# Attention's numerators as three rounded products of high and low parts

### What does this kernel compute?

```python
q = elu(qk[..., :c]) + 1.0
k = elu(qk[..., c:]) + 1.0
q_rope, k_rope = rope(q), rope(k)
z = 1.0 / (einsum('bhnd,bhmd->bhnm', qh, k_mean) + 1e-06)
kv = einsum('bhnd,bhne->bhde', k_rope, vh) * (1.0 / n)
attn = einsum('bhnd,bhde->bhne', q_rope, kv) * z
x = shortcut + (attn + lepe(v)) * act_res @ out_w + out_b
# later: second convolution, norm, fc1, gelu, fc2; and the ternary gated block
```

### Which lines change?

The masked, rotated sums are kept as a high part (`kve_hi`, a rounded copy) and a low part (`kve_lo`, a subtraction), both made by VectorE. GpSimd splits each tile of q in the same way: a copy into `q_hi`, then a subtraction into `q_lo`, which lies where `qa` lay. The numerators are then hi·hi, hi·lo and lo·hi in fp32r, three matmuls for each chunk, by the function `split_product` that the projections use. The splits of tiles 0 and 1 are at the start of step -3, that of tile i+3 follows the halo of tile i+2 in step i. `q_hi` shares its place with `pe_hi` (for tile 1 with `pm_hi`).

```diff
+COPIES = 3
...
-        kve = keep("kve", [P, BATCHES, KC, P])
+        kve_hi, kve_lo = (keep(n, [P, BATCHES, KC, P], F32R) for n in ("kve_hi", "kve_lo"))
...
+        q_hi = [place(f"q{i}_hi", [P, KC, TOK], at_, F32R) for i, at_ in enumerate((RA + 41216, RD + 57600))]
+        q_lo = place("q_lo", [P, NT, KC, TOK], RA, F32R)
...
+            def split_q(i):
+
+                pool.wait_ge(s["e_den"], i // NT + 1)
+                pool.wait_ge(s["q_in"], 16 * (i + 1))
+                if i == 1:
+                    for n in range(2):
+                        pool.wait_ge(s["q_saved"][n], slot_count(TILES - 2 + n))
+                else:
+                    pool.wait_ge(s["g_prod"], i)
+                high = q_hi[i == 1]
+                pool.tensor_copy(high[:], qa[:, i % NT]).then_inc(s["q_split"], 1)
+                pool.wait_ge(s["q_split"], 2 * i + 1)
+                pool.tensor_tensor(q_lo[:, i % NT], qa[:, i % NT], high[:].bitcast(F32), ALU.subtract) \
+                    .then_inc(s["q_split"], 1)
+
             for i in E_STEPS:
                 if valid(i + 2):
                     halo(i + 2, x1, "g_x1", 1, "x1_halo")
+                if i == E_STEPS[0]:
+                    split_q(0)
+                    split_q(1)
+                if i > E_STEPS[1] and valid(i + 3):
+                    split_q(i + 3)
...
             def copy_rotated(b, n):
                 e.wait_ge(s["e_rot"], 2 * b + n + 1)
-                e.tensor_copy((kvr[:], kve[:, b])[n], rotated).then_inc(s["e_copied"], 1)
+                e.tensor_copy((kvr[:], kve_hi[:, b])[n], rotated).then_inc(s["e_copied"], 1)
+                if n == 1:
+                    e.wait_ge(s["e_copied"], COPIES * b + 2)
+                    e.tensor_tensor(kve_lo[:, b], rotated, kve_hi[:, b].bitcast(F32), ALU.subtract) \
+                        .then_inc(s["e_copied"], 1)
...
             def denominators(b):
                 e.wait_ge(s["q_in"], 16 * NT * (b + 1))
-                e.wait_ge(s["e_copied"], 2 * BATCHES)
+                e.wait_ge(s["e_copied"], COPIES * BATCHES)
...
             def numerators(i):
                 e.wait_ge(s["f_z"], i + 1)
-                e.wait_ge(s["q_in"], 16 * (i + 1))
+                e.wait_ge(s["q_split"], 2 * (i + 1))
                 for k in range(KC):
-                    last = e.matmul(X[:, k, :], kve[:, i // NT, k, :], qa[:, i % NT, k, :], start=True, stop=True)
+                    last = split_product(e, X[:, k, :], lambda _: kve_hi[:, i // NT, k, :], lambda _: kve_lo[:, i // NT, k, :],
+                                         lambda _: q_hi[i == 1][:, k, :], lambda _: q_lo[:, i % NT, k, :], 1)
                 last.then_inc(s["f_num"], 1)
```

More of the change, by code:

```diff
@@ L229 @@
     "xg_in", "xg_hi", "x_split", "gate_mm", "up_mm", "silu_d", "gated", "u_hi", "u_lo", "h1_mm", "h1_gelu",
-    "down_mm", "out_sum", "y_in", "b_products",
+    "down_mm", "out_sum", "y_in", "b_products", "q_split",
     "out_stored", "checked", "bits_max", "bits_sum", "flag_set",
@@ L2301, in add_kv @@
                 e.wait_ge(s["d_vcopied"], i + 1)
-                e.wait_ge(s["e_copied"], 2 * (i // NT))
+                e.wait_ge(s["e_copied"], COPIES * (i // NT))
                 for n in range(SUB):
@@ L2312, in rotate_kv @@
                 e.wait_ge(s["e_masked"], b + 1)
-                e.wait_ge(s["e_copied"], 2 * b + n)
+                e.wait_ge(s["e_copied"], COPIES * b + n)
                 for k in range(KC):
```

### What does the profiler show before the change?

The page is one execution under the profiler, slowest core; times in us unless marked ns, Lnnn a source line. Parts: engine busy times, 40 slices in busy tenths (PEclk is TensorE's granted clock), DMA queues, the critical chain, the costliest instruction groups (busy, mean ns, idle before and its releaser), DMA issues.

```text
span 1033.3 us, 15807 instructions
## 1 busy us (share of the span) xinstructions
PE 997.0 (96%) x5972; PEld 867.5 (84%) x5972; DVE 744.8 (72%) x973; ACT 601.3 (58%) x875; POOL 195.6 (19%) x193
## 2 busy tenths in 40 slices
PE   3999999999999999999999999999999999999998
PEld 3778877788777787777788889989998999999998
DVE  6874689654547869988876586876878867776664
ACT  4788667667526365566555555555547554665444
POOL 3444246352603100000000131330300000000000
PEclk9999999999999999999999999999999999999999
DMA  8989715868696635534302773325493323222301
GB/s 318 409 247 368 235 50 184 304 201 249 208 347 204 209 135 207 183 102 163 123 21 82 261 269 102 103 82 184 173 380 140 123 82 123 82 86 85 116 22 43
DMA packets 63277, 180.99 MB, mean 175 GB/s; under 512 B 5040, under 2 KB 17840, under 8 KB 59568
## 3 DMA queue, kind: packets, MB, share of 16 engines
q1 hardware_dynamic: 63200, 179.95, 49.9%
HBM read 122.26 MB, written 66.06 MB: 182 GB/s over the span
## 4 chain that ended last, share of the span: by engine, by line
PE 73%; DVE 6%; issue 3%; ACT 2%; POOL 1%; DMA 0%; DVEq 0%; ACTq 0%
PE pr L2327 51%; PE pr L212 11%; PE pr L2505 6%; DVE x L1595 1%; PE pr L2457 1%; PE pr L205 1%; PE pr L2305 1%; DVE h_lo L1901 1%; PE pr L198 1%; DVE conv L1595 0%; PE pr L2450 0%; DMA h_s<-silu 0%; DVE st_h L1562 0%; ACT L1236 0%; ACT h_hi L1391 0%
## 5 line engine op out<-in xcount | busy, mean ns | idle before, releaser
L2327 PE MATMUL pr<-xp_hi,wb 128*128 128x256 f32 x1344 | 315.4, 281 | 0.2
L2327 PE MATMUL pr<-xp_lo,wb 128*128 128x256 f32 x1344 | 314.9, 279 | 0.0
L2327 PEld LDWEIGHTS pr<-xp_lo,wb 128*128 128x128 f32 x1344 | 254.1, 189 | 0.6
L2327 PEld LDWEIGHTS pr<-xp_hi,wb 128*128 128x128 f32 x1344 | 252.1, 188 | 2.4 <-issue 1.8
L2327 PE MATMUL pr<-u_hi,ring 128*128 128x512 f32 x256 | 102.6, 401 | 1.8 <-POOL u_lo L984 1.0
L2327 PE MATMUL pr<-u_lo,ring 128*128 128x512 f32 x256 | 100.1, 391 | 0.0
L1451 ACT CAST xp_hi<-tf 128x1024 fp32r<-128x1024 f32 x48 | 50.3, 1047 | 41.2 <-DVE tf L2040 17.0
L2052 DVE TENSOR_TENSOR xp_lo<-tf,xp_hi 128x1024 fp32r<-128x1024 f32 x48 | 60.3, 1256 | 12.5 <-ACT xp_hi L1451 12.4
L1391 ACT ACTIVATE hf<-pr,fb 128x512 f32<-128x512 f32 x64 | 44.2, 691 | 30.5 <-PE pr L212 21.3
L2327 PEld LDWEIGHTS pr<-u_hi,ring 128*128 128x128 f32 x256 | 48.1, 188 | 14.3 <-issue 3.2
L2327 PEld LDWEIGHTS pr<-u_lo,ring 128*128 128x128 f32 x256 | 48.2, 188 | 10.4 <-issue 0.7
(11 more groups left out here) (230 smaller groups left out, 2328.6 us busy)
## 6 DMA issues: line engine op xcount, KB each, us to landing
ring<-w_s SPq DMA_DIRECT2D x42, 512.0 KB, 7.4
uf<-h_s SPq DMA_DIRECT2D x16, 1024.0 KB, 5.1
wb<-s_s SPq DMA_DIRECT2D x8, 1024.0 KB, 9.4
wb<-w_s SPq DMA_DIRECT2D x6, 1024.0 KB, 11.2
vw<-v_s SPq DMA_DIRECT2D x8, 514.0 KB, 6.5
xt<-x SPq DMA_DIRECT2D x8, 512.0 KB, 6.7
xn_s<-xh SPq DMA_DIRECT2D x8, 512.0 KB, 8.4
stage<-w_gated SPq DMA_DIRECT2D x2, 2048.0 KB, 14.0
```

The source lines that it names most:

```text
L2327: return e.matmul(bank, w.bitcast(dt), v_.bitcast(dt), start=first, stop=last, skip_group_check=True)
```

### What were the times without the change?

| | |
|---|---|
| median of three runs | 1035.15 us (1033.93 to 1036.62) |
| profiled execution | 1035.08 us, span 1033.3 us |
| TensorE matmuls busy | 997.0 us (96%), 5972 instructions |
| VectorE busy | 744.8 us (72%) |
| ScalarE busy | 601.3 us (58%) |
| GpSimd busy | 195.6 us (19%), 193 instructions |
| granted TensorE clock | 0.998 |
| share of the chain of waits | PE 73%, DVE 6%, issue 3%, ACT 2%, POOL 1% |

### Faster or slower?

Slower: a run takes 0.74% more time than it did.

The changed kernel takes 1042.5 us (median; 1041.47 to 1045.27) against 1034.59 us before in the same comparison: ratio 1.0074, 95% interval 1.0058 to 1.0090, so about 7.7 us more.

A forecast was written before the change was run, and what follows sets the result against it. TensorE was taken to bound the attention stage where the change acts. The terms -2.8 to -3.6, +0.8 and +0.45 us were summed to about -2.2 us, giving 1032.9 us, range 1030.8 to 1034.8 us.

The forecast's parts named there:

- TensorE saves 0.35 us for a tile, or up to 0.45 us: Attention numerators: six rounded products replace four fp32 passes, 1.38 against 1.72 us a tile; 2.8 to 3.6 us less over eight.
- Two tiles' savings are absorbed where VectorE sets the pace: In one long stretch the chain runs through VectorE and ScalarE, so two tiles' savings, about 0.8 us, miss the end.
- The low part of the masked sums costs 0.4 to 0.5 us at the denominators: Denominators already wait for VectorE's copy, so the second batch's added subtraction is paid in full, 0.4 to 0.5 us.
- GpSimd's splits come in time and so cost nothing, unless they slow VectorE: Eight q splits of 5 us each on GpSimd, later ones ending some 4 us before the numerators: no cost unless VectorE slows.
- The strongest way to a slower kernel: A GpSimd split over 9 us or slowed VectorE: TensorE waits 1 us in six tiles, about 1039 us; chance of slower 0.08.

### Why was the prediction wrong?

The prediction said 1032.9 us, a gain of 0.2%, and the kernel takes 1042.5 us, a loss of 0.74%.

**The main cause.** The time is lost by GpSimd's splits of q, because they read SBUF while VectorE has instructions with two SBUF inputs to run, and one that starts beside such a GpSimd instruction ends only about 0.55 us after it. With the splits added to the kernel before, their results read by nothing and the numerators left in fp32, the kernel took 1047.01 us against 1035.29 us (ratio 1.0109, interval 1.0093 to 1.0126). With each split replaced by four memsets, 3.8 us in sum against 3.4 us for an undisturbed split but reading nothing, it took 1034.83 us (ratio 0.9999). In the changed kernel VectorE's subtraction for the low part of fc1's output (`h_lo`), 0.69 us before, takes up to 2.88 us. The Trainium skill, page "SBUF — State Buffer", section "Who interferes with whom", states this: "A DVE instruction with two SBUF inputs contends with a GpSimd instruction that reads SBUF, not with one that only writes it". The traces agree in both halves: up to 2877 ns beside the splits, at most 700 ns beside the memsets.

**TensorE saves 0.35 us for a tile, or up to 0.45 us, 2.8 to 3.6 us in all.** Right at 0.35 us. With the rounded products but without the splits, the distance between the numerators of two tiles fell from 28.94 to 28.57 and 28.59 us, by 0.27 to 0.43 us and 0.35 us on average over five such distances, and the kernel took 1032.19 us (ratio 0.9974, interval 0.9961 to 0.9986). Of that gain the profiles show 1.3 us ahead of the kernel's last part; the rest fell in that part, which the change does not touch and where the granted clock was 1.00 in place of 0.99. The tile savings of 2.8 us, less what the next two points take (0.65 and 0.46 us), leave 1.7 us. The forecast gain was 2.2 us; its own terms add up to 1.55 to 2.35 us, whose middle is 1.95 us.

**Two tiles' savings are absorbed where VectorE sets the pace, about 0.8 us.** Right: with the products alone these two distances went from 31.42 to 31.50 us and from 29.45 to 29.32 us, where a full saving would have been 0.35 us each. So 0.65 us was absorbed.

**The low part of the masked sums costs 0.4 to 0.5 us at the denominators.** Right: TensorE's wait there went from 0.61 to 1.07 us, now for the low part (`kve_lo`).

**GpSimd's splits come in time and so cost nothing, unless they slow VectorE.** The first half is right, and with room: a split took 3.5 to 4.4 us for the assumed 5, that of tile 6 ended 6.7 us before its numerators, and the one with the least room, that of tile 2, 3.2 us before. The conclusion drawn from it is the step that failed. It looked at when GpSimd's result is needed, and not at what GpSimd's reading does to the engine next to it. The clause "unless they slow VectorE" named the right mechanism and then put no term for it into the sum. The runs showed one of 10 to 11 us in its place: the changed kernel took 1042.5 us with the splits and 1032.19 us without them (10.3 us), and the splits alone cost 11.3 us. The profile of the kernel before already had such a hold-up: beside GpSimd's subtraction that started at 331.64 us, two convolution taps took 2.45 us, where four undisturbed ones take 2.93 us, and ended 0.54 us after it.

**The strongest way to a slower kernel: TensorE waits 1 us in each of six tiles, 1039 us, with a chance of slower of 0.08.** Right mechanism, too small and far too unlikely. In the last two tiles the distance grew by 1.2 and 1.3 us although the products had become 0.35 us shorter, so the hold-up cost some 1.6 us there. To tiles 3 and 4 the distance grew by 2.75 and 2.38 us, and to tile 5 by 2.17 us with a share of lower clock in it. The start of tile 0 moved by 1.55 us, of which 0.78 us is a wait for the held `z_parts`. Only the distances to tiles 1 and 2 shrank, by 0.33 and 0.43 us. It was not bad luck of timing: the splits of tiles 2 to 7 stand behind the halos, and each of the six ran beside `h_lo` subtractions or convolution taps of VectorE, all with two SBUF inputs.

**Why an instruction of VectorE moves TensorE at all.** The held `h_lo` does not feed the numerators. It keeps one of two buffers of fc1's gelu, ScalarE waits for it (14.8 us in all between 285 and 620 us, 6.3 us before), ScalarE's copy of the denominators stands behind those gelus, and the numerators cannot overwrite the bank before that copy is done. TensorE's wait for the copy is 1.2 to 1.8 us in the last four tiles, where before it was 0.2 us in a single one.

**Left open.** Which VectorE instructions are held is read from rows and was not tried by a run of its own. Of those with one large SBUF input the rows show both kinds: the reciprocal kept its 3.35 us with GpSimd reading beside it, while a TENSOR_SCALAR of 0.49 us took 1.02 us beside GpSimd's copy and 1.16 us beside memsets, which read nothing. With GpSimd's copy alone, and no subtraction, the kernel took 1036.24 us (interval of the ratio 0.9996 to 1.0018), so how the loss divides between the copy and the subtraction is known only roughly: most of it needs the subtraction. What the rounded products save by themselves is known only as 1.3 to 2.8 us, since the mean clock differs between executions.

### What carries over to other kernels?

Before work is moved to an idle GpSimd, list the VectorE instructions that will run beside it and mark those with two SBUF inputs; each that starts beside a GpSimd instruction which reads SBUF should be taken to end after it. Look for such a meeting in the profile of before, which has its price: here two convolution taps of 2.45 us. An instruction with one large input is not safe by that alone, as the TENSOR_SCALAR of 0.49 us shows that took 1.16 us beside memsets. Price that hold-up along VectorE's own readers, double buffers above all, and put the price into the sum even where GpSimd's result comes in good time. In the trace such a hold-up has no releaser: it is a longer duration of an instruction that nobody changed, and "issue" in the chain of waits.

### What did the runs show of the hardware?

- GpSimd's copy of 128x1024 took 1.04 us and its subtraction 2.39 us, and up to 1.58 and 2.73 us where a two-input instruction of VectorE was under way at their start. An `h_lo` that started 0.02 us ahead of the copy took its usual 0.69 us, and the copy 1.58 us; one that started 0.89 us into the subtraction took 2.39 us.
- In the changed kernel the seven single `z_parts` and `h_lo` instructions (512 elements a partition) that started beside a split took 0.78 to 2.77 us, and each ended 0.54 or 0.55 us after the GpSimd instruction. Their own time is 0.69 to 0.75 us, so most of their work lay behind the GpSimd instruction: a standstill, and no slower pace.
- Six rounded products of 512 columns took 1.66 us in the chain with the start behind a wait, where four fp32 passes take 1.72 us; in the steady rhythm of steps the six are 0.35 us shorter.
- In two profiled executions, of the changed kernel and of the splits alone, the granted clock fell after TensorE had stood idle for 1.77 us in front of the numerators of tile 4: in the changed kernel 0.62 and 0.81 in the two stretches of 3 us behind it, part of them at 1.2 GHz, the rest at 2.4 GHz. There the products of that tile started up to 0.43 us apart, where products start 0.23 us apart elsewhere.
